# Order of the first loads, and small work of the first attention stage moved from VectorE to GpSimd

## The edit

The loads of keys and queries move to SyncE's queue, right behind that of x. VectorE no longer norms the context tokens, adds the output bias to x, scales w1c, forms the mean products (`features`) or sums for the first eight heads' variances: GpSimd does these. The statistics of the context tokens stay on VectorE, now behind `queries0`. VectorE's last two steps of the first variances move to head 9; the variances of the last eight heads are written in another order of operations. TensorE has 12 dummy matmuls instead of 22 before x is ready, 7 instead of 9 around the first queries, and 4 instead of 2 before `temperature1(0)`. `WARM` is unchanged.

```diff
 def load_first(sp, nc, t, s, dram):
     sp.dma_start(t["first"][:, :], dram["first"]).then_inc(s["first_loaded"], 16)
+    sp.dma_start(t["keys"][:, :], dram["keys"]).then_inc(s["keys_loaded"], 16)
+    sp.dma_start(t["queries"][:, :], dram["queries"]).then_inc(s["queries_loaded"], 16)
     sp.dma_start(t["values"][:, :], dram["values"]).then_inc(s["values_loaded"], 16)
...
+def features(pool, st, nc, t, s):
+    pool.wait_ge(s["k_ready"], QUADS)
+    pool.wait_ge(s["q_ready"], QUADS)
...
+def first_sums(pool, st, nc, t, s):
+    pool.wait_ge(s["e1_used"], GH)
+    mean, spread, square, scaled, inner = (t["vs"][n][:, :] for n in range(5))
+    b = t["bst"][0]
+    st.mark(nc.gpsimd.tensor_tensor(mean, b[:, :, 1], b[:, :, 4], ALU.add))
+    st.done(nc.gpsimd.tensor_tensor(spread, b[:, :, 1], b[:, :, 4], ALU.subtract))
+    st.mark(nc.gpsimd.tensor_tensor(square, mean, mean, ALU.mult))
+    st.mark(nc.gpsimd.tensor_tensor(scaled, spread, spread, ALU.mult))
+    st.done(nc.gpsimd.tensor_tensor(inner, b[:, :, 2], b[:, :, 5], ALU.add))
+    st.done(nc.gpsimd.tensor_scalar(scaled, scaled, SK / 4.0, None, ALU.mult))
+    nc.gpsimd.tensor_tensor(t["vs"][6][:, :], inner, scaled, ALU.add).then_inc(s["first_sums"], 1)
...
 def gpsimd_program(pool, nc, t, s, dram):
...
     root_scale(pool, st, nc, t, t["cmv"][:, :, 1], t["cr1"][:, :], t["crstd"][:, :], LN_EPS, s["c_scales"])
+    for j in range(KT):
+        ins = nc.gpsimd.tensor_scalar(t["CN"][:, j, :], t["CN"][:, j, :], t["cmv"][:, j, 0:1], t["crstd"][:, j:j + 1],
+                                      ALU.subtract, ALU.mult)
+    ins.then_inc(s["cn_ready"], 1)
...
     low_parts(1)
+    pool.wait_ge(s["consts_loaded"], 16)
+    for f, c in enumerate((-1.0 / (SQ * SK), -1.0 / SQ, 1.0 / (SQ * (SK - 1.0) * (SK / 2) ** 2))):
+        nc.gpsimd.tensor_scalar(t["w1c"][:, f, :], t["w1c"][:, f, :], c, None, ALU.mult).then_inc(s["w1c_ready"], 1)
+    pool.wait_ge(s["xn_ready"], 1)
+    nc.gpsimd.tensor_tensor(t["X"][:, :, :], t["X"][:, :, :], ...).then_inc(s["bo_added"], 1)
...
     low_parts(3)
+    features(pool, st, nc, t, s)
     pool.wait_ge(s["features"], 1)
+    first_sums(pool, st, nc, t, s)
...
 def attention0_tensor(pe, nc, t, s):
...
-    keep_busy(nc, t, 16, 1)
+    keep_busy(nc, t, 10, 1)
     pe.wait_ge(s["first_loaded"], 16)
-    keep_busy(nc, t, 6, 1)
+    keep_busy(nc, t, 2, 1)
...
     keys(0)
-    keep_busy(nc, t, 3, 1)
     queries(0)
-    keep_busy(nc, t, 6, 1)
+    keep_busy(nc, t, 7, 1)
...
         if h == GH + 2:
-            keep_busy(nc, t, 2, 6)
+            keep_busy(nc, t, 4, 6)
             temperature1(0)
...
 def attention0_scalar(act, nc, t, s, dram):
-    act.dma_start(t["keys"][:, :], dram["keys"]).then_inc(s["keys_loaded"], 16)
-    act.dma_start(t["queries"][:, :], dram["queries"]).then_inc(s["queries_loaded"], 16)
...
 def attention0_vector(dve, st, nc, t, s):
...
-    dve.wait_ge(s["values_loaded"], 16)
-    token_stats(dve, st, nc, t["CN"], t["cstats"], t["cmv"], KT, s["c_stats"])
     keys0()
     dve.wait_ge(s["bq_ready"], 1)
     queries0()
-    dve.wait_ge(s["c_stats"], 1)
-    normed(dve, nc, t, t["CN"], t["CN"], t["cmv"], t["crstd"], KT, s["c_scales"], s["cn_ready"])
+    dve.wait_ge(s["values_loaded"], 16)
+    token_stats(dve, st, nc, t["CN"], t["cstats"], t["cmv"], KT, s["c_stats"])
...
-    constants()
     row_min(0)
     for h in range(H0):
...
+        if h == GH + 1:
+            first_variances()
...
-        if h % GH == GH - 1:
+        if h == H0 - 1:
             variances(h // GH)
-        if h == GH - 1:
-            features()
```

More of the change, by code:

```diff
@@ L242, in tensors @@
     two("vs", [P, GH * QT], n=8)
+    two("vl", [P, GH * QT], n=5)
+    sb("sums", [P, GH * QT, 2])
     two("fvar", [P, GH * QT], n=GROUPS)
@@ L323, in semaphores @@
     dve_steps pool_steps v0_set zeros_set eps_set
-    x_stats x_root x_scale xn_ready xt_mm xt_ready k_mm k_high k_ready q_mm q_high q_ready v_mm v_out bq_ready k_whole q_whole
+    x_stats x_root x_scale xn_ready w1c_ready bo_added xt_mm xt_ready k_mm k_high k_ready q_mm q_high q_ready v_mm v_out bq_ready k_whole q_whole
     c_stats c_scales cn_ready ct_mm ct_out lv_ready
-    s1_mm s1_min e1_ready e1_used max_mm max_out max_rows0 max_rows1 f_ready features m1_mm g1 m2_mm g2 m3_mm
+    s1_mm s1_min e1_ready e1_used max_mm max_out max_rows0 max_rows1 f_ready first_sums features m1_mm g1 m2_mm g2 m3_mm
     logt_ready invt_ready t_ready s2_mm e2_ready pv_mm ot0_out ot0_mm on_ready on_mm on_out wo0_mm x1_ready
@@ L439, in split_weights @@
     return nc.gpsimd.tensor_tensor(low, raw, high.bitcast(F32), ALU.subtract)
+def features(pool, st, nc, t, s):
+    pool.wait_ge(s["k_ready"], QUADS)
+    pool.wait_ge(s["q_ready"], QUADS)
+    st.done(nc.gpsimd.tensor_tensor(t["ksum"][:, :], t["ksum"][:, :], t["qsum"][:, :], ALU.mult))
+    for i in range(GROUPS):
+        ins = nc.gpsimd.tensor_tensor(
+            t["prodsel"][:, i * GH:(i + 1) * GH].rearrange("p (g k) -> p g k", g=SIDE),
+            t["sel"].rearrange("p (g a) -> p g a", a=1).to_broadcast([P, SIDE, GQ]),
+            t["ksum"][:, i * GQ:(i + 1) * GQ].rearrange("p (a k) -> p a k", a=1).to_broadcast([P, SIDE, GQ]), ALU.mult)
+    ins.then_inc(s["features"], 1)
+def first_sums(pool, st, nc, t, s):
[9 more added lines that the diff above has]
+    nc.gpsimd.tensor_tensor(t["vs"][6][:, :], inner, scaled, ALU.add).then_inc(s["first_sums"], 1)
+    pool.wait_ge(s["first_sums"], 1)
 def gpsimd_program(pool, nc, t, s, dram):
@@ L464, in gpsimd_program @@
     low_parts(1)
+    pool.wait_ge(s["consts_loaded"], 16)
+    for f, c in enumerate((-1.0 / (SQ * SK), -1.0 / SQ, 1.0 / (SQ * (SK - 1.0) * (SK / 2) ** 2))):
+        nc.gpsimd.tensor_scalar(t["w1c"][:, f, :], t["w1c"][:, f, :], c, None, ALU.mult).then_inc(s["w1c_ready"], 1)
+    pool.wait_ge(s["xn_ready"], 1)
+    nc.gpsimd.tensor_tensor(t["X"][:, :, :], t["X"][:, :, :],
+                            t["boB"].rearrange("p (a d) -> p a d", a=1).to_broadcast([P, QT, D]), ALU.add).then_inc(s["bo_added"], 1)
     pool.wait_ge(s["ct_out"], 1)
@@ L586, in temperature1 @@
     def temperature1(i):
+        pe.wait_ge(s["w1c_ready"], 3)
         pe.wait_ge(s["features"], 1)
@@ L1027, in row_min, with first_variances @@
                                 ALU.min).then_inc(s["s1_min"], 1)
+    def first_variances():
+        dve.wait_ge(s["first_sums"], 1)
+        st.done(nc.vector.reciprocal(t["vs"][7][:, :], t["vs"][2][:, :]))
+        nc.vector.tensor_tensor(t["fvar"][0][:, :], t["vs"][6][:, :], t["vs"][7][:, :], ALU.mult).then_inc(s["f_ready"], 1)
     def variances(i):
         dve.wait_ge(s["e1_used"], (i + 1) * GH)
-        m, d, m2, dd, r, r2, v, _ = (x[:, :] for x in t["vs"])
+        inverse, spread, square, inner, outer = (x[:, :] for x in t["vl"])
+        both = t["sums"][:, :, :]
         b = t["bst"][i]
-        st.mark(nc.vector.tensor_tensor(m, b[:, :, 1], b[:, :, 4], ALU.add))
-        st.mark(nc.vector.tensor_tensor(d, b[:, :, 1], b[:, :, 4], ALU.subtract))
-        st.mark(nc.vector.tensor_tensor(m2, b[:, :, 2], b[:, :, 5], ALU.add))
+        st.mark(nc.vector.tensor_tensor(both, b[:, :, 1:3], b[:, :, 4:6], ALU.add))
+        st.mark(nc.vector.tensor_tensor(spread, b[:, :, 1], b[:, :, 4], ALU.subtract))
+        st.wait(later=1)
+        st.mark(nc.vector.tensor_tensor(square, both[:, :, 0], both[:, :, 0], ALU.mult))
+        st.wait(later=1)
+        st.mark(nc.vector.scalar_tensor_tensor(inner, spread, SK / 4.0, spread, ALU.mult, ALU.mult))
         st.wait()
-        st.mark(nc.vector.tensor_tensor(dd, d, d, ALU.mult))
-        st.mark(nc.vector.reciprocal(r, m))
+        st.mark(nc.vector.reciprocal(inverse, square))
+        st.mark(nc.vector.tensor_tensor(outer, inner, both[:, :, 1], ALU.add))
         st.wait()
[L1041 to L1044, removed]
+        nc.vector.tensor_tensor(t["fvar"][i][:, :], outer, inverse, ALU.mult).then_inc(s["f_ready"], 1)
     def temperature_log(i):
@@ L1098, in attention0_vector @@
     ins.then_inc(s["on_ready"], 1)
+    dve.wait_ge(s["bo_added"], 1)
     dve.wait_ge(s["wo0_mm"], 1)
```

## The program it belongs to

```python
# per core: x 256 x 128, ctx_1024 512 x 128, 16 heads of 8 columns
Q, K, V = linear(layernorm(x)), linear(ctx), linear(ctx)
qk = Q @ K.T                              # per head, 256 x 512
scores = qk / sqrt(8)
mean_sim = scores.mean()                  # per head
max_sim = scores.max(-1).mean()
entropy = var(softmax(scores), ddof=1).mean()
t = exp(clip(MLP([mean_sim, max_sim, entropy]), log 0.1, log 10))   # 3-64-64-1, gelu
x = x + linear(softmax(qk / (2 * t)) @ V)
# then: x += top-1 mixture of 8 experts; x += attention of layernorm(ctx) to x, 8 heads, masked;
#       x += top-2 mixture of 8 experts with a shared expert
```

## The kernel as it stood

| | value |
|---|---|
| time, median of 3 | 191.66 us |
| profiled execution, its own time | 191.8 us |
| its span on the slowest core | 190.0 us |
| PE, DVE, ACT, POOL busy | 95%, 61%, 61%, 23% |
| chain of waits, share of PE | 71% |
| PE dummy matmuls (L117) | 195, 51.0 us busy |

### One profiled run, no edit

How to read it: one execution, slowest core, us unless ns; L and a number is a source line. 1 busy time by engine, 2 the same in 40 slices (tenths; PEclk the granted TensorE clock), 3 DMA queues, 4 the chain that set the end, 5 groups by cost and what they waited for, 6 DMA issues and landing times.

```text
span 190.0 us, 3233 instructions; the slowest of 8 cores (188.4 to 190.0 us)
## 1 busy us (share of the span) xinstructions
PE 180.3 (95%) x1185; PEld 119.6 (63%) x1194; DVE 115.0 (61%) x307; ACT 116.0 (61%) x218; POOL 44.0 (23%) x49
## 2 busy tenths in 40 slices
PE   7998999999999999999999999999899999989893
PEld 2433454444344555566999997688677676646892
DVE  0379999998986130157231416497857757364895
ACT  3426998586867879756544565557676566414630
POOL 4020595499921200000675230000000000000000
PEclk9999999999999999999999999999999999999999
DMA  5999500000000420055740000025200000000000
GB/s 126 231 363 333 214 3 0 2 2 0 0 3 3 134 114 3 0 205 203 161 86 0 0 0 5 2 68 125 55 3 0 0 3 0 0 3 2 0 0 28
DMA packets 4119, 11.80 MB, mean 62 GB/s; under 512 B 488, under 2 KB 1800, under 8 KB 3464
## 3 DMA queue, kind: packets, MB, share of 16 engines
q1 hardware_dynamic: 3816, 10.80, 18.8%
q10 hardware_dynamic: 288, 0.80, 1.6%
HBM read 9.09 MB, written 0.13 MB: 49 GB/s over the span
## 4 chain that ended last, share of the span: by engine, by line
PE 71%; DVE 11%; ACT 7%; DMA 5%; issue 3%; POOL 1%; ACTq 0%; DVEq 0%; POOLq 0%
PE ps L106 15%; PE ps L117 14%; PE ps L1142 8%; PE ps L1404 6%; DMA queries<-in_queries 5%; PE ps L1381 4%; PE ps L667 4%; PE ps L575 4%; PE ps L629 4%; PE ps L1368 2%; ACT e1all L884 2%; PE ps L1369 1%; ACT L825 1%; PE ps L1685 1%; DVE e1all L1561 1%
## 5 line engine op out<-in xcount | busy, mean ns | idle before, releaser
L117 PE MATMUL ps<-zeros 128*128 128x512 bf16 x195 | 51.0, 397 | 2.2 <-DVE zeros L985 1.2
L117 PEld LDWEIGHTS ps<-zeros 128*128 128x128 bf16 x204 | 19.0, 101 | 26.0 <-issue 8.8
L884 ACT ACTIVATE e1all<-ps,minv 128x512 f32<-128x512 f32 x32 | 20.4, 698 | 9.0 <-DVE minv L1026 8.9
L106 PE MATMUL ps<-XnTp,W1p 128*128 128x256 f32 x150 | 21.7, 290 | 0.4 <-ACT XnTp L1171 0.3
L1470 ACT ACTIVATE e1all<-e1all,mn 128x768 f32<-128x768 f32 x16 | 15.0, 937 | 11.0 <-DVE mn L1561 10.8
L1068 DVE BATCH_NORM_STATS2 bst<-e1all 128x6 f32<-128x512 f32 x32 | 20.4, 680 | 0.4 <-ACT e1all L884 0.2
L1026 DVE TENSOR_REDUCE minv<-ps 128x2 f32<-128x1024 f32 x16 | 19.3, 1214 | 2.1 <-PE ps L575 2.1
L106 PEld LDWEIGHTS ps<-XnTp,W1p 128*128 128x128 f32 x150 | 18.8, 189 | 1.5 <-ACT XnTp L1171 0.8
L1177 ACT ACTIVATE e1all<-ps,late 128x256 f32<-128x256 f32 x32 | 12.5, 472 | 10.1 <-PE ps L106 10.1
L439 POOL TENSOR_TENSOR W1p<-W1raw,W1p 128x512 fp32r<-128x512 f32 (+1 forms) x10 | 15.4, 1545 | 0.8
L1142 PE MATMUL ps<-W,e1all 128*128 128x128 f32 x128 | 15.5, 276 | 0.0
(11 more groups left out here) (221 smaller groups left out, 303.6 us busy)
## 6 DMA issues: line engine op xcount, KB each, us to landing
W1raw<-in_eW SPq DMA_DIRECT2D x2, 1024.0 KB, 13.6
W<-in_eW SPq DMA_DIRECT2D x2, 1024.0 KB, 11.6
W1raw<-in_up SPq DMA_DIRECT2D x1, 1152.0 KB, 5.9
e1all<-in_wod SPq DMA_DIRECT2D x1, 832.0 KB, 9.1
e2all<-in_wqkv SPq DMA_DIRECT2D x1, 768.0 KB, 10.8
Kc<-e2all SPq DMA_DIRECT2D x2, 384.0 KB, 4.4
keys<-in_keys ACTq DMA_DIRECT2D x1, 516.5 KB, 6.1
Kc<-Kc SPq DMA_DIRECT2D x1, 384.0 KB, 3.9
```

Source lines behind the costliest of these rows:

```text
L106: mm = nc.tensor.matmul(out, lhsT(i), rhs(j), start=(n == 0), stop=(n == len(PASSES) - 1))
L117: nc.tensor.matmul(t["ps"][:, bank, :], t["zeros"][:, 0:P], t["zeros"][:, :], start=True, stop=True)
L884: a = nc.scalar.activation(t["e1"][h % NE1ST][:, q, :], ps[:, 2 * (h % 2) + q, :], ACT.Exp, scale=-1.0, bias=t["minv"][h // GH][:, h % SID ...
```

## A guess before measuring

The prediction took the queries' load to bound the start and TensorE's fixed order to pace the first pass behind it. 2.5 + 0.7 - 0.4, about 2.8 us gained, gave 188.9 us, range 187.4 to 190.8.

## Measured

The kernel now needs 1.0% less time.

The changed kernel takes 189.8 us (189.76 and 189.82) against 191.69 before: ratio 0.9897, interval 0.9878 to 0.9915, so 2.0 us are gained (1.6 to 2.3), in the range that was predicted but 0.8 us short of the 2.8 that the sum gave. The ratio leaves out the other two of its four executions, in which one core's TensorE clock fell and which took 195.8 and 196.4 us, longer than the kernel before.

The account below looks back on a forecast made before the run.

Parts of the forecast that it names:

- the sum: Whole kernel: 2.5 us at the first scores, plus 0.7, minus 0.4 for dummies, about 2.8 us gained, so 188.9 us.
- The queries bound the start, and the order of the bytes decides: Kernel start: about 0.65 MB less ahead of the queries at 259 GB/s, first scores near 10.2 us, 2.5 us gained.
- Work off VectorE starts the first minimum at once, 0.5 to 0.7 us: First row minimum: without VectorE's norming and scaling first, TensorE's order decides the third head's scores, gaining 0.5 to 0.7 us.
- Taking the variances off VectorE at head 7 gives nothing there: First pass behind head 7: TensorE's 11 dummies stay, 2.37 us, so moving first variances and features off VectorE gives nothing.
- The give-back is two dummies, 0.4 us, and GpSimd has room: Before the first temperature: two more dummies cost 2/11 of 2.37, or 0.4 us; GpSimd has room for the new work.
- The other side, a start at half clock that eats the gain: Start: fewer dummies halve TensorE's clock, early gain lost; extra dummies and late GpSimd give about 192.2 us; slower, chance 0.06.

## Review

### Why the prediction was right on the time and where its sum was wrong

**The main cause.** The gain of 2.0 us (ratio 0.9897) is made before the third head's scores, which start at 14.84 us on the latest core instead of 17.41. It needs both halves of the change. With the new loads alone, and enough dummies that TensorE's clock kept up, the kernel was 0.56 us faster than before; with the moved work alone, which gives back 0.95 us later on, it was no faster (ratio 1.0012); with both it was 2.0 us faster, after giving back 1.0. In the starts of the third head's scores on the latest core: loads alone 0.52 us ahead, work alone 0.68, both 2.57. The new order brings the queries 2.3 us and x 2.1 us sooner on core 2 (the keys not: 7.2 us against 6.8), and puts the values behind them; with the loads alone VectorE got the values at 9.8 us. As long as VectorE takes the context's statistics from the values before it finishes the first keys and queries, it waits there instead, and norms the context before the first minimum. The moved work frees it of both; alone, it still waits for the queries.

**The queries bound the start, and the order of the bytes decides: right.** They landed at 8.0 us instead of 10.3 at the same rate, 267 against 259 GB/s. With values and constants ahead of them on the same single queue they landed at 11.0. The prediction had 2.5 us for the first scores and it was 2.1 (12.73 to 10.63 on core 2). The queries themselves came 2.3 us sooner, but the start now runs through the keys, which came no sooner: their product waited for the load until 7.28 us, and the scores follow it through a step of ScalarE and two of VectorE. That term was 0.4 us too large.

**Work off VectorE starts the first minimum at once, 0.5 to 0.7 us: right.** It starts at 11.46 us instead of 14.84, and the third head's scores are 4.09 us behind the first instead of 4.68: 0.59 us, where the sum had taken the upper end, 0.7. TensorE's own dummies decide there now. In the kernel before, three of the eight cores did not have this wait: their values landed by 8.1 us, and the third head's scores were 4.09 or 4.10 us behind the first already then. The slowest cores, which set the time, had it.

**Taking the variances off VectorE at head 7 gives nothing there: right by the trace.** TensorE's 11 dummies behind head 7 stay, and VectorE now idles 1.05 us ahead of the next minima. No run put this work back alone.

**The give-back is two dummies, 0.4 us, and GpSimd has room: this step failed.** What was given back is 1.0 us, and not by the dummies. With two dummies instead of four the stretch from the third head's scores to the second scores of the second pass took 33.26 us on a core with the full clock, with four 33.27, against 32.29 in the kernel before. It was VectorE, which holds the chain from 35.6 to 45.5 us in the changed kernel: the last product of the first variances was put there, at a time when GpSimd is in a 1.26 us subtract, and took 1.22 us instead of 0.17; the second step of the logarithm met the next subtract and took 1.25 us instead of 0.83 (in the kernel before, too, it ended with a subtract, which had begun 0.47 us ahead of it). With GpSimd merely started later, and all four dummies still there, both took 0.17 us, the stretch took 32.36 us and the kernel was at 189.0 us. I had counted GpSimd's time and not asked what its long operations do to VectorE's short ones beside them. The early errors and this one point the same way, 0.4, 0.1 and 0.6 us, hence 1.7 us on core 2 instead of 2.8. The measured gain of 2.0 us is 0.3 us more than this core shows, a difference that its interval (1.6 to 2.3) covers.

The Trainium skill, page SBUF — State Buffer, section "Who interferes with whom", says that a VectorE instruction with two inputs in SBUF contends with a GpSimd instruction that reads SBUF, and one in a 2-port mode with any, and that the later one blocks until the other is done. The traces agree: the product of two SBUF tiles ended at 39.48 us, 0.04 behind the subtract, and the minima from PSUM ran 1.2 us beside the same subtracts as without them. The logarithm's step has one input, and no trace names its mode, but it too ended with the subtract (45.53 and 45.50 us).

**The other side, a start at half clock that eats the gain: not in the changed kernel, but near.** In 5 to 18 us its granted clock is 1.00 on core 2. With the loads alone TensorE paused 1.50 us ahead of the first scores and then ran at a granted clock of 0.68 to 0.78; 11 dummies took 4.22 us instead of 2.54 and the kernel gained nothing. The changed kernel met its fall of the clock at a place that the prediction had not looked at, behind a pause at 47.4 us (last section).

### What to carry to other kernels

Before counting an earlier load as a gain, ask which load has become the last one, and which engine asks for it first: an order of loads and an order of work are one change, and each half alone was worth 0.56 and 0 us here against 2.0 together. When GpSimd has spare time, look at when its long two-input operations run as well as how much: a 0.17 us operation of VectorE that is on the chain should not be placed beside a 1.26 us subtract. Two dummy matmuls that filled a wait for another engine cost nothing here (33.27 us with them, 33.26 without), and without them the clock fell on more cores.

### What the runs showed of the hardware

- A load at the head of a queue lands sooner when the other queue is empty. The load of x, 192 KB, was issued at 0.73 us in both kernels; with keys on ScalarE's queue beside it, it took 5.0 us on core 2 (3.7 to 5.4 on the eight cores), with keys behind it on the same queue 2.9 us (2.2 to 3.2). The Trainium skill, page DMA: Bandwidth & Descriptors, section "Issuing engines are not separate DMA queues", says that loads from different engines run on the same 16 DMA engines and interleave. The traces agree.
- The granted clock was seen to fall behind short pauses of a TensorE that is otherwise busy. In the changed kernel it pauses 0.71 us at 47.4 us, waiting for the first exponentials of the second pass; on core 2 nothing follows the same pause, on core 7 the clock is at 0.50 from about 51 to 64 us and the core takes 194.6 us instead of 188. With the moved work alone, which has the same pause of 0.70 us, one core had a mean clock of 0.96 in two of ten executions. With two dummies fewer ahead of the first temperature there is one more pause of 0.35 us at 38.4 us, and the clock fell on three or four cores in each of four executions (196.1 to 201.8 us). With GpSimd held back the 0.70 us pause was gone, and all cores kept at least 0.996 in each of four executions. What else decides whether a given core's clock falls stays open.
- Moving the context's norming from VectorE to GpSimd made four operations of 128x128 take 3.13 us instead of 1.12, off the chain.
